# A graph layer on one core: narrower weights matmuls, and joining matmuls split over two column halves of the TensorE array

## The chip, the core and the metric

The kernel runs on 1 core of one Trainium2 chip, as one launch. The metric is the device time of one execution in microseconds (us), as the median of several runs. Before the change it is 4091.91 us, the median of 3 runs (4090.44 to 4092.78).

## What is computed

One equivariant graph layer over 12,500 nodes and 400,000 edges, then a residual and a layer norm. The edges are sorted by their destination `dst`. Cut to what matters:

```
h      = [s @ lin1_ws, v @ lin1_wv] * a            per node, 160 numbers (64 scalars, 32 vectors)
hid    = silu(edge_scalars @ fc_w1)                per edge, 64
w      = hid @ fc_w2                               per edge, 224 weights in 5 parts
es, ev = h[edge_src]                               gather, 160 numbers per edge
mid    = products of w, es/ev and the 4 edge attributes
agg    = segment_sum(mid, edge_dst)                per node
out    = gate(sc(x) + agg @ lin2);  x = layernorm(x + out)
```

## The kernel before

**Setup** (`setup_block`, first 100 us): `h` is computed and stored to HBM as `h_table`, weights and edge columns are loaded, and nine conditions on the sorted edges are counted. If all hold, the fast path runs; it is the one that is timed.

**The main loop** (`edge_block`) works on tiles of 128 edges. There are 3125 real tiles, four to a quad, so 782 quads; eight quads make a round, with 97 full rounds and a last one of six quads. For every quad:

- GpSimd (POOL) issues four indirect DMAs, one per tile (`gather`, L666): each fetches the 128 rows of `h_table` that the tile's edges name into `rows`, which has room for eight quads. Before every second quad it waits until TensorE has summed an older one.
- TensorE computes the edge weights, `weights` (L1006): two matmuls, each with a stationary 128x128 block of `hid` (two tiles' hidden values, one in the upper and one in the lower 64 rows) and the moving matrix `m.fc2`. `fc2` holds the 224 columns of `fc_w2` twice, at columns 0 and 256, for the upper and the lower rows; the columns from 224 to 255 are zero. So one matmul gives both tiles' weights, in 480 columns of which 32 are a gap.
- Every second quad it also makes the next hidden values, `hidden` (L997, 512 columns).
- VectorE (DVE) waits for the weights and the gathered rows and forms the products `prod`, 14 blocks of 32 columns, 448 in all (L533 four times, L543, L544); then `shifts` (L864) and, for the next quad, the one-hot matrix `hot` (L838, every second quad) and `sel` (L852).
- TensorE sums a quad's tiles, `sum_tiles` (L1013): four matmuls, one for each tile, each on its own 32 columns of the array (`tile_position=(0, 32*j)`), 448 columns wide, into `pst`.
- ScalarE (ACT) copies `pst` to `tsum` (L739). TensorE joins the four tiles' sums, `combine` (L1021 and, with the quad before, L1023): a 128x128 matrix of shifts times `tsum`, 448 columns, into `psg`. Its 128 output rows are four groups of 32, one for each value of k; of group k only the five blocks that `picked` names are used (160 of the 448 columns), which ACT copies out to `aggsb` (L715) and stores to `agg_table` by a DMA (L734).

Once per round, a block of 128 nodes is finished: SP loads its sums and inputs (L592 to L595) after the quad that completes them is stored; TensorE turns them (L1030, L1036) and multiplies by the layer's weights (L1045), ACT and DVE apply gates, residual and norm, SP stores the rows.

All engines work in orders written out by hand, synchronised by counters. TensorE's order in a quad q is: weights of q+1; hidden, every second quad; a piece of the node block in some quads; `combine` of q-1; `sum_tiles` of q. After the last quad two more node blocks follow, each of which needs stores of the last quads.

Of the kernel before, what the change touches and what calls it, by code (L numbers as in the profile page):

```python
# [10 lines left out]
ACT = mybir.ActivationFunctionType  # L11
# [3 lines left out]
P = 128  # L15
N, E = 12500, 400000
S, V, HID = 64, 32, 64
F = S + 3 * V
SO = S + V
WN = 2 * S + 3 * V  # L20
PW = 14 * V
K4 = 4
AW = F
# [7 lines left out]
W = 32  # L31
# [6 lines left out]
PRING = 4  # L38
# [21 lines left out]
B5X, B4Z, B2A, B5Y, B2B, B4X, B5Z, B4Y, B3X, B1A = 0, 1, 2, 3, 4, 5, 6, 8, 9, 12  # L60
PICK = [(B3X, 1), (B2A, 1), (B5X, 2), (B5X, 1)]

CHUNKS = K4 * F // P

C_W = HID ** -0.5 * 16.0 ** -0.5
# [31 lines left out]
def picked(prod, k):  # L97

    first, step = PICK[k]
    if step == 1:  # L100
        return prod[:, V * first:V * (first + 5)]
    return prod[:, V * first:V * (first + 5 * step)].rearrange("p (b s c) -> p b s c", s=step, c=V)[:, :, 0, :]


def setup_block(nc, io, m):
# [316 lines left out]
def edge_block(nc, io, m):  # L422

    with ExitStack() as ctx:
        def sb(name, shape, dt=F32):
            return ctx.enter_context(nc.sbuf_tensor(name, shape, dt))

        def sem(name):
            return ctx.enter_context(nc.semaphore(name))

        es, es_loaded = m.es, m.es_loaded
        hid = sb("hid", [P, 2 * CH])
# [2 lines left out]
        prod = sb("prod", [P, PRING, QT, PW])  # L435
        hot = sb("hot", [P, 2, 2 * QT, W8])
        sel = sb("sel", [P, PRING, QT, K4, W8])
        tsum = sb("tsum", [P, 2, PW])
        shifts = sb("shifts", [P, PRING, 2, K4, W])
        aggsb = sb("aggsb", [P, 2, AW])  # L440

# [3 lines left out]
        xv = sb("nxv", [3 * V, P])  # L445
        turned = sb("turned", [P, CHUNKS, P])
        act_s = sb("act_s", [P, S])
# [11 lines left out]
        before = sb("before", [P, P])  # L459
# [6 lines left out]
        psw = [ctx.enter_context(nc.psum_tensor(f"psw{b}", [P, QT, 256], F32)) for b in range(2)]  # L466
        psx = ctx.enter_context(nc.psum_tensor("psx", [P, 2 * CH], F32))
        pst = [ctx.enter_context(nc.psum_tensor(f"pst_e{b}", [P, 512], F32)) for b in range(2)]
        psg = ctx.enter_context(nc.psum_tensor("psg", [P, 512], F32))
# [13 lines left out]
        tsum_copied = sem("tsum_copied")  # L483
# [205 lines left out]
        def _(act):  # L689
# [19 lines left out]
            def copy_out(q, i, b, free):  # L709
                act.wait_ge(quad_summed, q + 1)  # L710
                if free:
                    act.wait_ge(agg_stored[b], 16 * i)
                for k in range(K4):
                    r = slice(W * k, W * k + W)
                    ins = nc.scalar.activation(aggsb[r, b, :], picked(psg[r, :], k), ACT.Copy)  # L715
                ins.then_inc(agg_copied, 1)

            bases = [act.alloc_register(f"base{u}") for u in range(RING)]
# [17 lines left out]

            def copy_tiles(q, b):
                act.wait_ge(tiles_summed, q + 1)
                nc.scalar.activation(tsum[:, b, :], pst[b][:, 0:PW], ACT.Copy).then_inc(tsum_copied, 1)  # L739

            def node_copy(k, width, bufs):
                act.wait_ge(n_turned, 2 * k + 1)
# [65 lines left out]
            with act.Else():  # L808
                for q in range(E4_PIECES):
                    load_edges(q)  # L810
                with act.Fori(0, TILES) as t:
# [4 lines left out]
                    for h, bank in enumerate(pst):  # L816
                        ins = nc.scalar.activation(gsum[:, 2 * AW * h:2 * AW * h + 2 * AW], bank[:, 0:2 * AW], ACT.Copy)
# [173 lines left out]
        def _(pe):  # L991
# [7 lines left out]
            def weights(r, b):  # L999

                if b == 0:
                    pe.wait_ge(hid_ready, r + 1)
                for c in range(2):
                    both = psw[b][:, 2 * c:2 * c + 2, :].rearrange("p t w -> p (t w)")
                    at = CH * b + P * c
                    ins = nc.tensor.matmul(both[:, 0:256 + WN], hid[:, at:at + P], m.fc2[:], start=True, stop=True)  # L1006
                ins.then_inc(w_ready, 1)

            def sum_tiles(q, b):
# [7 lines left out]
            def combine(q, b, before):  # L1017

                pe.wait_ge(tsum_copied, q + 1)
                pe.wait_ge(shifts_ready, q + 1)  # L1020
                ins = nc.tensor.matmul(psg[:, 0:PW], shifts[:, q % PRING, 0, :, :], tsum[:, b, :], start=True, stop=not before)  # L1021
                if before:
                    ins = nc.tensor.matmul(psg[:, 0:PW], shifts[:, q % PRING, 1, :, :], tsum[:, 1 - b, :], start=False, stop=True)  # L1023
                ins.then_inc(quad_summed, 1)

            def node_turn(k, width, bufs, c, landed):
# [12 lines left out]
            def node_lin(k, width, bufs):  # L1039
                pe.wait_ge(n_freed, 3 * k + 2)  # L1040
                both, outs, outv = (bufs.lin[0:width, x:y] for x, y in ((0, 2 * SO), (0, SO), (SO, 2 * SO)))
                steps = [(both, bufs.turned[:, n, 0:width], m.w5[:, n, :]) for n in range(CHUNKS)]
                steps += [(outs, bufs.xs[:, 0:width], m.mscs[:]), (outv, bufs.xv[:, 0:width], m.mscv[:])]
# [46 lines left out]
            with pe.Else():  # L1090
                with pe.Fori(0, QUADS) as q:
                    for u in range(QT):
                        t = q * QT + u
# [5 lines left out]
                        for k in range(K4):  # L1099
                            at = AW * (k % 2)  # L1100
                            ins = nc.tensor.matmul(pst[k // 2][:, at:at + AW], gsel[:, k, :], picked(prod[:, 0, 0, :], k),
                                                   start=True, stop=True, skip_group_check=True)
# [15 lines left out]
def build(nc, io):  # L1118

    with ExitStack() as ctx:  # L1120
        def sb(name, shape, dt=F32):
            return ctx.enter_context(nc.sbuf_tensor(name, shape, dt))

        m = Shared()
        m.h = nc.dram_tensor("h_table", (N, F), F32).ap()
        m.agg = nc.dram_tensor("agg_table", (AGG_ROWS, K4 * AW), F32).ap()
        m.src = sb("src_cols", [P, TILES], I32)
        m.dst = sb("dst_cols", [P, TILES], I32)
        m.local = sb("dst_in_window", [P, TILES])
        m.e4 = sb("e4_cols", [P, TILES, K4])  # L1130
        m.base = sb("window_base", [1, QUADS], I32)
        m.off = sb("tile_offset", [P, QUADS, 2])
        m.misses = sb("misses", [1, 1], I32)
        m.a = sb("a_cols", [P, NBLK])
        m.ahalf = sb("a_half", [P, NBLK])
        m.ident = sb("ident", [P, P])
        m.earlier = sb("earlier", [P, P])
        m.win = sb("win", [P, W])
        m.shift = sb("shift", [P, K4, W])
        m.spare = sb("spare", [P, 1], I32)  # L1140
        m.fc1 = sb("fc1", [P, P])
        m.fc2 = sb("fc2", [P, 256 + WN])
        m.mscs = sb("mscs", [S, SO])
        m.mscv = sb("mscv", [3 * V, 3 * V])
        m.w5 = sb("w5", [P, CHUNKS, 2 * SO])
        m.es = sb("es", [P, 2 * CH])
        m.es_loaded = ctx.enter_context(nc.semaphore("es_loaded"))
        setup_block(nc, io, m)
        edge_block(nc, io, m)
# [38 lines left out]
```

## Time and profile before

| | |
|---|---|
| median of 3 runs | 4091.91 us |
| profiled execution, span from first to last instruction | 4084.7 us |
| PE (TensorE) busy | 4015.6 us, 98% |
| POOL (GpSimd) busy | 2991.5 us, 73% |
| DVE / ACT busy | 59% / 50% |
| granted TensorE clock, mean over the span | 0.997 of full speed |
| DMA | 125 GB/s in the mean |

The profiled execution is told by its span; its own time outside it is not listed, and the runs' median lies 7.2 us above the span. An fp32 matmul stands in the trace as two records (so 782 quads with two weights matmuls each are 3128 records of L1006), each with its own weight load (PEld). Ends of matmul records are modelled and overlap the next; the distance from one start to the next is the time that a matmul takes in a stream. "issue" is idle time in which the engine waited for nothing that the profile shows.

### The profile page before, as it was taken

How to read it: one execution, taken by the hardware profiler on the slowest of the kernel's cores; microseconds unless marked ns; L12 is line 12 of the kernel's file. 1: busy time of each engine (PE TensorE's matmuls, PEld its weight loads, DVE VectorE, ACT ScalarE, POOL GpSimd, SP SyncE). 2: the span in 40 equal slices, each digit the busy share in tenths (PEclk: the TensorE clock that was granted, in tenths of full speed). 3: DMA queues.
4: the chain of work that ended last, by engine and by line, in shares of the span. 5: the costliest groups of instructions: out<-in, count | busy, mean ns of one | idle time of the engine just before them, and what ended most of it. 6: DMA issues, size and time to landing. Idle time of an engine off the chain costs nothing.

```text
span 4084.7 us, 58263 instructions
## 1 busy us (share of the span) xinstructions
PE 4015.6 (98%) x15455; PEld 1721.3 (42%) x15455; DVE 2428.8 (59%) x7621; ACT 2022.3 (50%) x5178; POOL 2991.5 (73%) x3136
## 2 busy tenths in 40 slices
PE   8999999999999999999999999999999999999998
PEld 6344444444444444444444444444444444444443
DVE  4556665665666666655666566655566666665654
ACT  3345455554545554555455554545454545455554
POOL 0777777777777777777777777777777777777774
PEclk9999999999999999999999999999999999999999
DMA  7544444444444444444444444444444444444443
GB/s 219 158 126 120 124 124 120 124 120 124 122 124 121 124 120 124 120 126 120 123 123 121 124 120 124 122 124 119 124 120 124 120 124 120 124 119 127 120 125 89
DMA packets 395275, 510.13 MB, mean 125 GB/s; under 512 B 71267, under 2 KB 277808, under 8 KB 394580
## 3 DMA queue, kind: packets, MB, share of 16 engines
q0 software_dynamic: 150000, 256.20, 25.3%
q10 hardware_dynamic: 175802, 180.62, 14.9%
q1 hardware_dynamic: 69162, 69.75, 5.8%
q8 instruction: 124, 2.03, 0.2%
q14 instruction: 187, 1.53, 0.1%
HBM read 426.23 MB, written 80.06 MB: 124 GB/s over the span
## 4 chain that ended last, share of the span: by engine, by line
POOL 68%; issue 22%; PE 6%; DMA 1%; DVE 1%; ACT 0%; SPq 0%; POOLq 0%; ACTq 0%; DVEq 0%
POOL rows L666 68%; PE psw L1006 2%; PE pst_e L1013 1%; PE psg L1023 1%; PE psg L1021 1%; DMA rows<-h_table,src_cols 1%; PE psx L997 1%; DVE prod L533 0%; PE psx L1045 0%; DMA agg_table<-aggsb 0%; PE psw L1045 0%; DMA rows<-in_xT 0%; DMA nxv<-in_xT 0%; DVE prod L544 0%; ACT aggsb L715 0%
## 5 line engine op out<-in xcount | busy, mean ns | idle before, releaser
L666 POOL DMA_INDIRECT rows<-h_table,src_cols x3125 | 2990.0, 957 | 1052.7 <-issue 1050.2
L533 DVE TENSOR_TENSOR prod<-psw,rows 128x384 f32<-128x384 f32 (+2 forms) x3128 | 1212.0, 449 | 1552.4 <-DMA rows<-h_table,src_cols 1534.7
L1006 PE MATMUL psw<-fc,hid 128*128 128x480 f32 x3128 | 1471.8, 593 | 0.7 <-ACT hid L705 0.7
L715 ACT ACTIVATE aggsb<-psg 32x160 f32<-32x160 f32 x3128 | 920.7, 294 | 793.5 <-PE psg L1023 764.0
L1006 PEld LDWEIGHTS psw<-fc,hid 128*128 128x128 f32 x3128 | 531.2, 189 | 908.7 <-issue 905.7
L1013 PE MATMUL pst_e<-prod,sel 128*32 128x448 f32 x6256 | 750.7, 552 | 36.2 <-DVE prod L544 35.3
L1021 PE MATMUL psg<-tsum,shifts 128*128 128x448 f32 x1564 | 719.1, 541 | 0.0
L1023 PE MATMUL psg<-tsum,shifts 128*128 128x448 f32 x1562 | 715.3, 540 | 0.0
L705 ACT ACTIVATE hid<-psx 128x512 f32<-128x512 f32 x391 | 233.4, 597 | 537.0 <-PE psx L997 536.0
L739 ACT ACTIVATE tsum<-pst_e 128x448 f32<-128x448 f32 x782 | 424.8, 543 | 42.3 <-PE pst_e L1013 23.0
L1023 PEld LDWEIGHTS psg<-tsum,shifts 128*128 128x128 f32 x1562 | 297.1, 190 | 290.5 <-issue 290.5
L997 PE MATMUL psx<-es,fc 128*128 128x512 f32 x782 | 400.4, 593 | 4.2 <-issue 4.2
L1021 PEld LDWEIGHTS psg<-tsum,shifts 128*128 128x128 f32 x1564 | 274.7, 190 | 255.4 <-issue 255.4
L1013 PEld LDWEIGHTS pst_e<-prod,sel 128*32 128x32 f32 x6256 | 123.1, 108 | 550.9 <-issue 327.1
L864 DVE TENSOR_TENSOR shifts<-shift,tile_offset 128x256 f32<-128x256 f32 x782 | 323.7, 414 | 0.0
L543 DVE TENSOR_TENSOR prod<-psw,rows 128x256 f32<-128x256 f32 x782 | 322.2, 412 | 0.0
L544 DVE TENSOR_TENSOR prod<-psw,rows 128x256 f32<-128x256 f32 x782 | 321.7, 411 | 0.0
L852 DVE TENSOR_TENSOR sel<-hot,e_cols 128x128 f32<-128x128 f32 x782 | 224.0, 286 | 13.4
L997 PEld LDWEIGHTS psx<-es,fc 128*128 128x128 f32 x782 | 148.8, 190 | 170.3 <-issue 170.3
L754 ACT ACTIVATE act_s<-psx,a_cols 128x64 f32<-128x64 f32 x95 | 29.8, 313 | 327.1 <-PE psx L1045 327.1
L1045 PEld LDWEIGHTS psx<-w,turned 128*128 128x128 f32 x960 | 161.2, 190 | 41.1 <-issue 41.1
L705 ACT ACT_TABLE_LOAD x95 | 121.9, 1283 | 105.5 <-PE psw L1006 98.3
(142 smaller groups left out, 1302.4 us busy)
## 6 DMA issues: line engine op xcount, KB each, us to landing
es<-in_esP ACTq DMA_DIRECT2D x391, 256.0 KB
agg_table<-aggsb ACTq DMA_DIRECT2D x782, 80.0 KB
rows<-h_table,src_cols POOLq DMA_INDIRECT x3125
nag<-agg_table SPq DMA_DIRECT2D x96, 320.0 KB
h_table<-hrow ACTq DMA_DIRECT2D x24, 320.0 KB, 3.2
nxr<-in_x SPq DMA_DIRECT2D x96, 80.0 KB
out<-yn SPq DMA_DIRECT2D x95, 80.0 KB
xa<-in_xT SPq DMA_DIRECT2D x24, 256.0 KB, 2.6
```

Of the source, the lines that this page charges most:

```text
L533: return nc.vector.tensor_tensor(out, w_part, ev, ALU.mult)
L543: nc.vector.tensor_tensor(w2, w[:, :, 0:S].rearrange(halves, c=V), vec[:, :, 0:S].rearrange(halves, c=V), ALU.mult)
L666: nc.gpsimd.indirect_dma_start(out=rows[:, u * QT + j, :], out_offset=None, in_=m.h, in_offset=bass.IndirectOffsetOnAxis(ap=m.src[:, t:t + ...
L705: nc.scalar.activation(hid[:], psx[:], ACT.Silu, scale=HID ** -0.5).then_inc(hid_ready, 1)
L715: ins = nc.scalar.activation(aggsb[r, b, :], picked(psg[r, :], k), ACT.Copy)
L739: nc.scalar.activation(tsum[:, b, :], pst[b][:, 0:PW], ACT.Copy).then_inc(tsum_copied, 1)
L864: nc.vector.tensor_tensor(shifts[:, q % PRING, :, :, :].rearrange("p h k n -> p h (k n)"), m.shift[:].rearrange("p k n -> p (k n)").unsque ...
L997: nc.tensor.matmul(psx[:], m.fc1[:], es[:], start=True, stop=True).then_inc(hid_summed, 1)
L1006: ins = nc.tensor.matmul(both[:, 0:256 + WN], hid[:, at:at + P], m.fc2[:], start=True, stop=True)
L1013: ins = nc.tensor.matmul(pst[b][W * j:W * j + W, 0:PW], sel[:, q % PRING, j, :, :], prod[:, q % PRING, j, :], start=True, stop=True, tile_ ...
L1021: ins = nc.tensor.matmul(psg[:, 0:PW], shifts[:, q % PRING, 0, :, :], tsum[:, b, :], start=True, stop=not before)
L1023: ins = nc.tensor.matmul(psg[:, 0:PW], shifts[:, q % PRING, 1, :, :], tsum[:, 1 - b, :], start=False, stop=True)
```

## The change

Two edits, both of TensorE's matmuls.

1. `weights`: the moving matrix becomes 128x512 with a view of two pieces of 224 columns, and the output goes to the same two pieces of the bank, so that 448 columns are streamed and the gap of 32 is left out.
2. `combine`: each joining matmul of 128 output rows and 448 columns becomes two of 64 output rows: one on the lower 64 columns of the array (`tile_position=(0, 0)`, k = 0 and 1) that streams two pieces of 160 columns, and one on the upper 64 (`tile_position=(0, 64)`, k = 2 and 3) that streams columns 0 to 287. Each half lists only columns that its k use. `joined` tells ACT's copy where k's 160 columns now lie. `tsum` grows to 512 columns, so that the view of two pieces is within it.

```diff
+LOW_AT = V * PICK[1][0]
+LOW_STEP = V * (PICK[0][0] - PICK[1][0])
+HIGH = V * (PICK[2][0] + 5 * PICK[2][1] - 1)
...
+def joined(sums, k):
+
+    if k < 2:
+        return sums[:, AW * (1 - k):AW * (2 - k)]
+    return picked(sums, k)
...
-        tsum = sb("tsum", [P, 2, PW])
+        tsum = sb("tsum", [P, 2, 512])
...
-                    ins = nc.scalar.activation(aggsb[r, b, :], picked(psg[r, :], k), ACT.Copy)
+                    ins = nc.scalar.activation(aggsb[r, b, :], joined(psg[r, :], k), ACT.Copy)
...
-                    both = psw[b][:, 2 * c:2 * c + 2, :].rearrange("p t w -> p (t w)")
                     at = CH * b + P * c
-                    ins = nc.tensor.matmul(both[:, 0:256 + WN], hid[:, at:at + P], m.fc2[:], start=True, stop=True)
+                    ins = nc.tensor.matmul(psw[b][:, 2 * c:2 * c + 2, 0:WN], hid[:, at:at + P],
+                                           m.fc2[:].rearrange("p (t w) -> p t w", t=2)[:, :, 0:WN], start=True, stop=True)
...
-                ins = nc.tensor.matmul(psg[:, 0:PW], shifts[:, q % PRING, 0, :, :], tsum[:, b, :], start=True, stop=not before)
-                if before:
-                    ins = nc.tensor.matmul(psg[:, 0:PW], shifts[:, q % PRING, 1, :, :], tsum[:, 1 - b, :], start=False, stop=True)
+                for h in range(1 + before):
+                    sums = tsum[:, b ^ h, :]
+                    low = sums[:, LOW_AT:LOW_AT + 2 * LOW_STEP].rearrange("p (s c) -> p s c", s=2)[:, :, 0:AW]
+                    nc.tensor.matmul(psg[0:2 * W, 0:2 * AW].rearrange("p (s c) -> p s c", s=2), shifts[:, q % PRING, h, 0:2, :], low,
+                                     start=(h == 0), stop=(h == before), tile_position=(0, 0))
+                    ins = nc.tensor.matmul(psg[2 * W:P, 0:HIGH], shifts[:, q % PRING, h, 2:K4, :], sums[:, 0:HIGH],
+                                           start=(h == 0), stop=(h == before), tile_position=(0, 2 * W))
...
-        m.fc2 = sb("fc2", [P, 256 + WN])
+        m.fc2 = sb("fc2", [P, 2 * 256])
```

The orders of ACT, DVE, POOL and SP stay as they are. TensorE's order of steps stays too; what one `combine` issues is different. Here it is in the last round, before (L1006 is `weights`, L997 `hidden`, L1021 and L1023 `combine`, L1013 `sum_tiles`, L1045 the node block's product):

```order
L1006 MATMUL psw<-fc,hid 128x480 x2
L997 MATMUL psx<-es,fc 128x512
L1021 MATMUL psg<-tsum,shifts 128x448
L1023 MATMUL psg<-tsum,shifts 128x448
L1013 MATMUL pst_e<-prod,sel 32x448 x4
```

The same quad after the change (L1017 is `weights`, L1009 `hidden`, L1036 and L1038 the lower and the upper half of `combine`, L1025 `sum_tiles`):

```order
L1017 MATMUL psw<-fc,hid 128x2x224 x2
L1009 MATMUL psx<-es,fc 128x512
L1036 MATMUL psg<-tsum,shifts 64x320
L1038 MATMUL psg<-tsum,shifts 64x288
L1036 MATMUL psg<-tsum,shifts 64x320
L1038 MATMUL psg<-tsum,shifts 64x288
L1025 MATMUL pst_e<-prod,sel 32x448 x4
```

Two matmuls of 448 columns have become four of 320 and 288 in turn, and the weights' 480 columns two pieces of 224. At the very end of the main loop, before (L1030 turns a node block's sums, L1036 their last fifth):

```order
L1013 MATMUL pst_e<-prod,sel 32x448 x4
L1030 MATMUL psw<-ident,rows 128x128 x4
L1021 MATMUL psg<-tsum,shifts 128x448
L1023 MATMUL psg<-tsum,shifts 128x448
L1036 MATMUL psw<-ident,rows 128x128
```

And after (L1046 and L1052 are those two steps now):

```order
L1025 MATMUL pst_e<-prod,sel 32x448 x4
L1046 MATMUL psw<-ident,rows 128x128 x4
L1036 MATMUL psg<-tsum,shifts 64x320
L1038 MATMUL psg<-tsum,shifts 64x288
L1036 MATMUL psg<-tsum,shifts 64x320
L1038 MATMUL psg<-tsum,shifts 64x288
L1052 MATMUL psw<-ident,rows 128x128
```

The last `combine` still stands behind the turning of a node block that has to be loaded first.

## Rows read from the trace of the kernel before

**Rows 1.** The page, busy time by engine (us, share of the span, instructions).
```profile
PE 4015.6 (98%) x15455; PEld 1721.3 (42%) x15455; DVE 2428.8 (59%) x7621; ACT 2022.3 (50%) x5178; POOL 2991.5 (73%) x3136
```
**Rows 2.** The page, chain of work that ended last, by engine.
```profile
POOL 68%; issue 22%; PE 6%; DMA 1%; DVE 1%; ACT 0%; SPq 0%; POOLq 0%; ACTq 0%; DVEq 0%
```
**Rows 3.** Who waited for whom: us in total, times, longest us.
```profile
DVE prod L533 <- DMA rows<-h_table,src_cols: 1534.7, 766, 6.2
POOL rows L666 <- issue: 1050.2, 3117, 101.0
...
DVE prod L533 <- PE psw L1006: 16.9, 6, 3.8
...
POOL rows L666 <- PE pst_e L1013: 2.4, 8, 0.3
```
**Rows 4.** Line L666: ns min/median/max and first to last start; its group (mean ns).
```profile
L666 POOL DMA_INDIRECT rows<-h_table,src_cols x3125: 942/946/1197, 103.2 to 4043.9; - x196
...
L666 POOL DMA_INDIRECT rows<-h_table,src_cols x3125 | 2990.0, 957 | 1052.7 <-issue 1050.2 <-PE pst_e L1013 2.4
```
**Rows 5.** Timeline of PE: start, us, engine, line, operation, count.
```profile
3987.97 0.96 PE L1013 MATMUL pst_e<-prod,sel 128*32 128x448 f32 x8
...
4022.93 0.96 PE L1013 MATMUL pst_e<-prod,sel 128*32 128x448 f32 x8
4023.82 1.88 PE L1006 MATMUL psw<-fc,hid 128*128 128x480 f32 x4
4025.53 1.02 PE L997 MATMUL psx<-es,fc 128*128 128x512 f32 x2
4026.39 0.92 PE L1021 MATMUL psg<-tsum,shifts 128*128 128x448 f32 x2
4027.14 0.92 PE L1023 MATMUL psg<-tsum,shifts 128*128 128x448 f32 x2
4027.99 0.96 PE L1013 MATMUL pst_e<-prod,sel 128*32 128x448 f32 x8
```
**Rows 6.** Timeline of DVE and POOL beside it.
```profile
4026.73 0.41 DVE L544 TENSOR_TENSOR prod<-psw,rows 128x256 f32<-128x256 f32 x1
...
4027.24 1.06 POOL L666 DMA_INDIRECT rows<-h_table,src_cols  x1 [0.30 <-issue]
4027.40 0.28 DVE L852 TENSOR_TENSOR sel<-hot,e_cols 128x128 f32<-128x128 f32 x1
...
4028.60 0.95 POOL L666 DMA_INDIRECT rows<-h_table,src_cols  x1 [0.30 <-issue]
```
**Rows 7.** The chain that ended last, from 4030 us on: start, us, what.
```profile
4033.16 0.78 PE psg L1021 x2
4033.94 0.77 PE psg L1023 x2
...
4036.34 3.29 DMA agg_table<-aggsb
...
4041.20 3.41 DMA nxv<-in_xT
...
4044.75 0.63 PE psx L1030 x4
...
4050.44 0.77 PE psg L1023 x2
...
4052.78 2.74 DMA agg_table<-aggsb
...
4060.27 1.18 PE psg L1021 x2
4061.45 1.51 PE psg L1023 x2
...
4072.80 4.60 PE psw L1045 x14
```
**Rows 8.** Stretches: us, busy by engine, granted TensorE clock, DMA share, GB/s.
```profile
4044.00:4060.00 16.00, 12.74 (x62) 6.22 (x63) 7.28 (x25) 6.76 (x20) 0.81 (x1) 1.00 0.23 62
4060.10:4063.80 3.70, 3.06 (x7) 1.09 (x5) 0.00 (x0) 1.39 (x4) 0.00 (x0) 0.55 0.00 0
```

More of the change, by code:

```diff
@@ L61 @@
 PICK = [(B3X, 1), (B2A, 1), (B5X, 2), (B5X, 1)]
+LOW_AT = V * PICK[1][0]
+LOW_STEP = V * (PICK[0][0] - PICK[1][0])
+HIGH = V * (PICK[2][0] + 5 * PICK[2][1] - 1)
+assert LOW_STEP >= AW and HIGH >= V * (PICK[3][0] + 5 * PICK[3][1])
 CHUNKS = K4 * F // P
@@ L738, in copy_tiles @@
                 act.wait_ge(tiles_summed, q + 1)
-                nc.scalar.activation(tsum[:, b, :], pst[b][:, 0:PW], ACT.Copy).then_inc(tsum_copied, 1)
+                nc.scalar.activation(tsum[:, b, 0:PW], pst[b][:, 0:PW], ACT.Copy).then_inc(tsum_copied, 1)
             def node_copy(k, width, bufs):
```

## The prediction, made before the changed kernel ran

> **What bounds the kernel now.** The busy table comes first, and it misleads: TensorE is busy 98% of the span and POOL 73% [rows 1], so TensorE looks like the bound. The chain of work that ended last says otherwise: 68% of it is POOL and 22% is "issue", 6% is PE [rows 2]. The waits say why. POOL's 3125 gathers had one idle stretch of 101 us before the first; otherwise their idle time is "issue" that recurs 3117 times, and TensorE held them up for 2.4 us in all [rows 3]. One gather takes 0.946 us in the median, 0.957 in the mean [rows 4], and 0.30 us lies before each [rows 6]. The first starts at 103.2 and the last at 4043.9 [rows 4], so 3124 steps take 3940.7 us: 1.261 us each, 40.37 us for a round of 32. POOL runs that series without a pause that anyone else causes, and it alone fills 96% of the span. DVE follows it: it waited for gathered rows before 766 of 782 quads, for weights six times [rows 3].
>
> TensorE is a close second. In its timeline near the end it runs a whole round (the summing at 3987.97 to the summing eight quads later at 4027.99) without an idle mark, in 40.02 us [rows 5]. That is 0.35 us per round, or 0.044 us per quad, below POOL. So two engines run at nearly one pace; the change takes work from the one that is not the bound.
>
> **What the change removes and adds per quad.** Durations are distances from start to start in the timeline of PE [rows 5]. Two records of 448 columns (L1021) take 0.75 us, two of 512 (L997) 0.86: both 0.84 ns per column and record.
>
> *Weights:* four records of 480 columns take 1.71 us, that is 1.61 for the columns and 0.10 more. 32 columns fewer in four records: **-0.11 us**. That the output becomes two pieces I cost at nothing here; the rival below prices it.
>
> *Joining:* four records of 448 columns, 1.50 us, become eight records, four of 320 on one half of the array and four of 288 on the other. Do the halves run side by side? `sum_tiles` answers: its eight records of 448 columns on four column strips take 0.89 us; one after another they would take 3.0. So I take the halves as concurrent: four times 320 columns, 1.07 us. There is a new cost: TensorE changes from the whole array to column halves and then to quarters, where it went from the whole to quarters directly. The rows show what such a change costs: L1023 takes 0.10 us more than L1021 when `sum_tiles` follows, `sum_tiles` takes 0.14 more than its two layers of 448 columns, and the weights behind it 0.10. The entry into quarters exists in both versions. For the new entry into halves I take 0.10 and half of the 0.10 that the weights lose, 0.15 in all, since half as many weight columns are loaded. Joining becomes 1.22 us: **-0.28 us**. The ends for the new entry: 0 (it hides), so -0.43; or all three surcharges again, 0.34, so -0.09.
>
> Together -0.39 us per quad, and a round of TensorE takes 40.02 - 8 x 0.39 = 36.9 us against POOL's 40.37.
>
> **What of it reaches the end.** In the loop, nothing that I can name. POOL waits for nobody, DVE waits for POOL, and a faster TensorE waits 3.5 us more per round for the products. Does the clock fall in these new pauses, each under a microsecond? From 4044 to 4060 us TensorE is busy 12.74 of 16 us, 80%, and the granted clock is 1.00 (2.4 GHz) [rows 8]; 36.9 of 40.37 is denser. I expect 2.4 GHz throughout. ACT's copies keep their shapes, and what is loaded and stored stays the same.
>
> After the last gathers the chain does go through TensorE, and there the saving counts [rows 7]. I walk it:
> 1. At 4027.99 TensorE starts to sum a quad whose products ended at 4026.73 + 0.41 = 4027.14 [rows 5, 6]. It is 0.85 us late, because it has no slack to catch up. With slack I leave it 0.05: -0.8.
> 2. The weights and the joining behind it: -0.11 and -0.28. So the store that starts at 4036.34 starts 1.2 us earlier, and with it the loads for a node block (from 4041.20) and its turning (4044.75).
> 3. Then a joining, weights and another joining, up to the store at 4052.78: -0.28 - 0.11 - 0.28 = -0.67. The loads and the next turning follow.
> 4. The last joining takes 1.18 + 1.51 = 2.69 us, with the clock at 0.55 in that stretch [rows 8]: scaled from 1.50 to 2.69, it saves 0.5.
>
> The sum: -0.8 - 0.39 - 0.67 - 0.5 = **-2.4 us**, and a span of 4084.7 - 2.4 = 4082.3. The ends of the entry cost move this to between -1.6 and -3.0. The profiled execution is known by its span; the median of the runs is 7.2 us above, so I forecast **4089.5 us**. The clock after 4060 us is a further unknown: the last block's product takes 4.60 us at the low level (1.2 GHz) on the chain; at 2.4 GHz it would take about half, so another pattern there is worth up to 2 us either way.
>
> **The unknown that sets the range.** Gathers are not all alike. The mean lies 11 ns above the median [rows 4]: 3125 x 11 ns = 34 us in all. One such gather, of 1.06 us, has DVE's `sel` (L852) starting inside it; its neighbour without, 0.95 [rows 6]. `sel` follows the products, and these the landing of the rows. TensorE's earlier steps move ACT's loads of edge data and its stores by about that 0.85 us against the gathers, which can move that landing, and so where `sel` falls. The ends: no gather is disturbed, -34 us; all 782 `sel` cost 0.11 us each, 86 in place of 34, +52. I take no change, since POOL and DVE themselves keep their order and lengths, and allow a third of the 34 us, 11, to either side.
>
> **Rivals.**
>
> *TensorE was the bound after all.* Then 782 x 0.39 = 305 us would go: 3787 us. For it speaks the 98%; against it the 2.4 us that POOL waited and the constant 0.30 us before each gather. Chance 0.02.
>
> *The gathers are disturbed less.* The place is L666, the price 10 to 34 us: about 4070. For it: landing times can move. Against it: nothing in the change aims there. Chance 0.11.
>
> *The gathers are disturbed more,* the same mechanism with the other sign, 11 to 52 us: about 4105. ACT's edge load moves forward into the landing of other rows. Chance 0.10.
>
> *TensorE becomes the bound.* This decides as soon as a quad costs TensorE more than POOL's 5.046 us, so if joining takes over 1.50 + 0.11 + 0.044 = 1.65 us. If the halves ran one after another they would take 4 x 0.268 + 4 x 0.241 + 0.15 = 2.19 us; a quad would take 5.00 - 0.11 + 0.69 = 5.58 us, and 782 quads 420 us more than now: 4510. Against it stands the 0.89 us of `sum_tiles` [rows 5]. Chance 0.03.
>
> *The output in two pieces slows the weights.* No row shows such a matmul at the full clock. With the joining at 1.22 us, a quad leaves 5.046 - 4.61 = 0.43 us, so the four weights records would have to take over 1.93 us in place of 1.50, 29% more per column, before it counts. At half the pace they take 3.0: a quad takes 6.11, and the time is about 4920. Chance 0.02; two pieces of 224 columns have one break. The Trainium skill states the rule behind this rival (PSUM — Partial Sum Buffer, "Specifications (TRN2)"): any access pattern that isn't contiguous slows matmuls significantly. By that rule the first edit would be a loss; the rows here neither bear it out nor refute it.
>
> *The change does not do what it says,* say the views stream as many columns as before. Then the time is 4090 to 4092; this can't be told from the forecast by time, and is counted with it.
>
> **How the numbers follow.** A measurement of this kernel can tell about 0.2% from no change, 8.2 us: 4083.7 to 4100.1. The forecast, with the gathers' disturbance within that of today by some 8 us, has the rest, 0.72, and all of it counts as the same. Faster: 0.02 + 0.11 = 0.13. Slower: 0.10 + 0.03 + 0.02 = 0.15. The range takes the forecast with 11 us for the gathers and 1 to 2 for the tail: 4077 to 4103. Outside lie the far rivals and the outer parts of the disturbed gathers, together under 2 in 10.
>
> **What would show it right or wrong.** Right: L666 still has a mean near 957 ns, and its last start lies within 11 us of 4043.9; DVE waits for rows in most quads; the two records of a half lie 0.27 us apart, the joining takes about 1.2 us from start to start; TensorE's pauses before `sum_tiles`, for `prod`, grow to some 3 us a round, its busy share falls to 90 to 96%, and the granted clock stays at 1.00 in the loop. Wrong: POOL waits for `pst_e` by more than a few us (TensorE is the bound); the halves' records stand one behind the other; the weights' records are over 0.48 us apart; or the mean of L666 moves by more than 3 ns, which is 10 us, while all the rest fits: then the steps of TensorE were right and the term left at zero was not.

## The result: 0.29% slower, with TensorE faster by what was forecast

The changed kernel takes 4103.91 us (median of 9 runs, 4100.16 to 4106.95) against 4092.52 us for the kernel before in the same comparison: a ratio of 1.0029, 95% interval 1.002 to 1.0038, or 11.4 us more. One of the nine runs of before took 8463.75 us; it is left out of the ratio. The forecast was 4089.5 us, and the range ended at 4103.

The profiled execution after the change spans 4101.8 us and is the one of 4103.91 us, 2.1 us longer than its span. Before, the span was 4084.7; if the same 2.1 belongs to it, that execution took 4086.8 us, 5.7 below its median. So the two profiles lie 17.1 us apart and the medians 11.4.

**TensorE did what was forecast.** The page's busy line, and PE's timeline over one quad (start, us, engine, line, operation, count):

```profile
PE 3763.6 (92%) x18581; PEld 1596.2 (39%) x18581; DVE 2429.2 (59%) x7621; ACT 2022.4 (49%) x5178; POOL 3012.4 (73%) x3136
```
```profile
2006.40 1.77 PE L1017 MATMUL psw<-fc,hid 128*128 128x448 f32 x4
2008.01 1.02 PE L1009 MATMUL psx<-es,fc 128*128 128x512 f32 x2
2008.96 0.48 PE L1036 MATMUL psg<-tsum,shifts 128*64 128x320 f32 x1
2008.96 0.70 PE L1038 MATMUL psg<-tsum,shifts 128*64 128x288 f32 x2
2009.28 0.43 PE L1036 MATMUL psg<-tsum,shifts 128*64 128x320 f32 x1
2009.50 0.41 PE L1038 MATMUL psg<-tsum,shifts 128*64 128x288 f32 x1
2009.55 0.43 PE L1036 MATMUL psg<-tsum,shifts 128*64 128x320 f32 x1
2009.74 0.41 PE L1038 MATMUL psg<-tsum,shifts 128*64 128x288 f32 x1
2009.82 0.43 PE L1036 MATMUL psg<-tsum,shifts 128*64 128x320 f32 x1
2010.18 0.96 PE L1025 MATMUL pst_e<-prod,sel 128*32 128x448 f32 x8
```

Weights to hidden is 1.61 us (before 1.71 [rows 5]). The lower half's records start 0.27 us apart (the first two 0.32), and the upper half's run beside them. Joining to summing is 2010.18 - 2008.96 = 1.22 us, and the hidden matmul ahead takes 0.95 in place of 0.86, the entry into column halves: 1.31 us where L1021 to L1013 took 1.60. So -0.10 and -0.29 per quad, for a forecast of -0.11 and -0.28.

**POOL did not.** Line L678 is the gather (before: L666, [rows 4]; ns min/median/max, then first and last start), with its group (busy us, mean ns):

```profile
L678 POOL DMA_INDIRECT rows<-h_table,src_cols x3125: 942/946/1203, 103.2 to 4064.9; - x196
```
```profile
L678 POOL DMA_INDIRECT rows<-h_table,src_cols x3125 | 3010.9, 963 | 1052.8 <-issue 1029.9 <-PE pst_e L1025 22.9
```

The median gather is what it was, 946 ns, and the idle time between gathers is the same to 0.1 us (1052.8 and 1052.7). The mean rose from 957 to 963 ns: busy 3010.9 - 2990.0 = 20.9 us more, and the last gather starts 21.0 us later. The 22.9 us now booked on `pst_e` are the same 0.30 us gaps under another name: no gap between two gathers is longer than 0.35 us in either kernel. Behind the last gather's start the span lasts 36.9 us where it lasted 40.8. The sum closes: 21.0 - 3.9 = 17.1 us, all of the difference between the spans. So the question is what makes some gathers longer.

**Where a long gather comes from.** DVE and POOL in the changed kernel, cut to the gathers, the steps of DVE that read two SBUF operands, and one product, which reads one from PSUM and one from SBUF (start, us, engine, line; [idle before]):

```profile
1638.98 0.41 DVE L556 TENSOR_TENSOR prod<-psw,rows 128x256 f32<-128x256 f32 x1
1639.02 0.95 POOL L678 DMA_INDIRECT rows<-h_table,src_cols  x1 [0.30 <-issue]
1639.31 0.41 DVE L876 TENSOR_TENSOR shifts<-shift,tile_offset 128x256 f32<-128x256 f32 x1
...
1640.27 0.95 POOL L678 DMA_INDIRECT rows<-h_table,src_cols  x1 [0.30 <-issue]
```
```profile
1654.10 0.41 DVE L876 TENSOR_TENSOR shifts<-shift,tile_offset 128x256 f32<-128x256 f32 x1
1654.16 1.17 POOL L678 DMA_INDIRECT rows<-h_table,src_cols  x1 [0.30 <-issue]
1654.43 0.29 DVE L864 TENSOR_TENSOR sel<-hot,e_cols 128x128 f32<-128x128 f32 x1
...
1659.16 0.41 DVE L876 TENSOR_TENSOR shifts<-shift,tile_offset 128x256 f32<-128x256 f32 x1
1659.39 1.01 POOL L678 DMA_INDIRECT rows<-h_table,src_cols  x1 [0.30 <-issue]
```

A `shifts` that starts inside a gather (1639.31) costs the gather nothing. One that starts in the pause ahead of a gather and is still running when it begins costs what is left of it, less some 0.12 us: started 0.06 us ahead it has 0.35 us left and the gather takes 1.17, 0.22 more than 0.95; started 0.23 us ahead it has 0.18 left and the gather takes 1.01. A product that runs as a gather begins costs it nothing: of the 1065 gathers of the changed kernel that began under one, none took over 0.96 us; the 485 that began under `shifts` took 1.05 us in the mean. Over the whole trace, the quads whose `shifts` starts 0.96 to 1.24 us after a gather's start (the end of POOL's period of 1.25 us) number 340 before and 472 after; the gathers that follow those carry 31 of the 36 us by which gathers exceed 946 ns before, and 51 of the 57 us after. Outside that stretch, `shifts` is followed by 4 us in each kernel. By the quad's number, the stretch holds 273 even and 67 odd quads before, 289 and 183 after: those that came in are odd ones.

`shifts` begins 2.13 us after the first product in both kernels, and the first product begins when the rows land. What moved is the landing. Counted from both timelines: ACT issues the next edge data (L693 before, L705 after) in the median 0.98 us ahead of the end of an odd quad's last gather before the change, 1.62 us ahead of it after. The rows of odd quads land 2.20 us after that end before, 2.10 after, in the median; within 1.9 us land 12% of the odd quads before and 41% after. A landing of 1.7 us, which most even quads have in both kernels, puts `shifts` right into the costly stretch. A faster TensorE, earlier edge loads, better landings, and therefore more collisions with the engine that bounds the kernel: that is the theory which the experiments test.

**The clock moved too.** Stretches of the changed kernel (us, busy by engine, granted clock, DMA share, GB/s):

```profile
2433.00:2441.00 8.00, 6.07 (x31) 2.10 (x29) 4.84 (x18) 3.49 (x10) 5.87 (x8) 1.00 0.66 178
2441.80:2445.00 3.20, 3.20 (x8) 1.52 (x5) 2.15 (x7) 0.54 (x1) 2.29 (x4) 0.50 0.29 71
203.00:4000.00 3797.00, 3509.55 (x17496) 1456.05 (x17495) 2275.64 (x7195) 1905.25 (x4861) 2884.94 (x2994) 0.99 0.46 122
```

After a wait of 1.99 us for `prod`, TensorE ran at half speed (1.2 GHz) for a while; between 203 and 4000 us it happened 23 times, and never there in the kernel before. DVE then waits for late weights more often:

```profile
DVE prod L545 <- DMA rows<-h_table,src_cols: 1457.3, 719, 6.3
...
DVE prod L545 <- PE psw L1017: 109.3, 46, 2.9
```

It was 16.9 us in 6 waits [rows 3]. So there is a rival with numbers: the clock's drops cost the time.

### The profile page after: what moved, and what is told of

It reads as the page before. It is cut to its first block, busy times and chain, and to the rows that moved or that the text cites. A ratio compares the mean times of both kernels' runs of the same rounds, so it can differ in the third digit from the quotient of the medians.

```text
span 4101.8 us, 64515 instructions
## 1 busy us (share of the span) xinstructions
PE 3763.6 (92%) x18581; PEld 1596.2 (39%) x18581; DVE 2429.2 (59%) x7621; ACT 2022.4 (49%) x5178; POOL 3012.4 (73%) x3136
## 4 chain that ended last, share of the span: by engine, by line
POOL 58%; issue 19%; PE 12%; DMA 5%; DVE 3%; ACT 0%; SPq 0%; DVEq 0%; POOLq 0%; ACTq 0%
POOL rows L678 58%; DMA rows<-h_table,src_cols 5%; PE psw L1017 4%; PE pst_e L1025 3%; DVE prod L545 2%; PE psx L1009 1%; PE psg L1038 1%; PE psg L1036 1%; DVE prod L556 0%; DVE prod L555 0%; DMA agg_table<-aggsb 0%; PE psx L1061 0%; DMA rows<-in_xT 0%; PE psw L1061 0%; PE psx L1046 0%
## 5 line engine op out<-in xcount | busy, mean ns | idle before, releaser
L678 POOL DMA_INDIRECT rows<-h_table,src_cols x3125 | 3010.9, 963 | 1052.8 <-issue 1029.9
L1017 PE MATMUL psw<-fc,hid 128*128 128x448 f32 x3128 | 1415.2, 576 | 0.7 <-ACT hid L717 0.7
L1025 PE MATMUL pst_e<-prod,sel 128*32 128x448 f32 x6256 | 755.3, 555 | 306.3 <-DVE prod L556 305.4
L1036 PE MATMUL psg<-tsum,shifts 128*64 128x320 f32 x3126 | 1009.0, 445 | 0.0
L1038 PE MATMUL psg<-tsum,shifts 128*64 128x288 f32 x3126 | 926.0, 419 | 0.0
L1017 PEld LDWEIGHTS psw<-fc,hid 128*128 128x128 f32 x3128 | 540.7, 193 | 879.2 <-issue 876.2
L1036 PEld LDWEIGHTS psg<-tsum,shifts 128*64 128x64 f32 x3126 | 363.4, 136 | 432.6 <-issue 360.4
L1038 PEld LDWEIGHTS psg<-tsum,shifts 128*64 128x64 f32 x3126 | 363.5, 136 | 149.3
L1009 PE MATMUL psx<-es,fc 128*128 128x512 f32 x782 | 405.0, 600 | 4.2 <-issue 4.2
L1025 PEld LDWEIGHTS pst_e<-prod,sel 128*32 128x32 f32 x6256 | 123.2, 108 | 715.0 <-DVE prod L556 568.1
L1009 PEld LDWEIGHTS psx<-es,fc 128*128 128x128 f32 x782 | 152.7, 195 | 155.9 <-issue 155.9
```

Of the source, the lines that this page charges most:

```text
L678: nc.gpsimd.indirect_dma_start(out=rows[:, u * QT + j, :], out_offset=None, in_=m.h, in_offset=bass.IndirectOffsetOnAxis(ap=m.src[:, t:t + ...
L1009: nc.tensor.matmul(psx[:], m.fc1[:], es[:], start=True, stop=True).then_inc(hid_summed, 1)
L1017: ins = nc.tensor.matmul(psw[b][:, 2 * c:2 * c + 2, 0:WN], hid[:, at:at + P], m.fc2[:].rearrange("p (t w) -> p t w", t=2)[:, :, 0:WN], sta ...
L1025: ins = nc.tensor.matmul(pst[b][W * j:W * j + W, 0:PW], sel[:, q % PRING, j, :, :], prod[:, q % PRING, j, :], start=True, stop=True, tile_ ...
L1036: nc.tensor.matmul(psg[0:2 * W, 0:2 * AW].rearrange("p (s c) -> p s c", s=2), shifts[:, q % PRING, h, 0:2, :], low, start=(h == 0), stop=( ...
L1038: ins = nc.tensor.matmul(psg[2 * W:P, 0:HIGH], shifts[:, q % PRING, h, 2:K4, :], sums[:, 0:HIGH], start=(h == 0), stop=(h == before), tile ...
```

## The experiments

Theory G: the gathers, disturbed by `shifts` and its like, set the time, and TensorE's pace only moves where these fall. Rival C: the drops of the clock. Rival H: the column halves cost time by themselves. Times are medians of the run and of the kernel before on the same chip; the ratio has its 95% interval. Chips differ: before is 4087.2, 4088.7, 4099.7 and 4087.4 us in the four groups below.

**Group one (before: 4087.2 us).**

*The first edit alone.*

```diff
-                    ins = nc.tensor.matmul(both[:, 0:256 + WN], hid[:, at:at + P], m.fc2[:], start=True, stop=True)
+                    ins = nc.tensor.matmul(psw[b][:, 2 * c:2 * c + 2, 0:WN], hid[:, at:at + P],
+                                           m.fc2[:].rearrange("p (t w) -> p t w", t=2)[:, :, 0:WN], start=True, stop=True)
```


> Only the first edit (448 columns for the weights; joining stays one full-array matmul of 448 columns). Theory G (gathers): the 12 us come from POOL, whose gathers are disturbed more often by DVE's two-input steps (shifts, sel), because TensorE runs earlier, ACT's edge load with it, and the rows of odd quads land earlier. With -0.11 us per quad TensorE gets a quarter of the slack, and still most of its lateness of about 1 us goes: mean of a gather 958 to 962 ns, time 4093 to 4102. Rival C (clock): the pauses of TensorE let the clock drop in short stretches and late weights hold up DVE; few pauses here, so 4088 to 4092 with a mean of 957. Rival H (the column halves cost time by themselves): 4088 to 4092.

Measured: 4096.13 us, ratio 1.0022 (1.0012 to 1.0031). Mean gather 961 ns, clock 0.998, 425 quads in the costly stretch.

*The second edit alone.*

```diff
-                ins = nc.tensor.matmul(psg[:, 0:PW], shifts[:, q % PRING, 0, :, :], tsum[:, b, :], start=True, stop=not before)
+                for h in range(1 + before):
...
```


> Only the second edit (joining in two column halves; weights stream 480 columns). Theory G: -0.28 us per quad, nearly all of the lateness gone: mean of a gather 960 to 964 ns, time 4097 to 4106. Rival C: fewer pauses than with both edits, 4092 to 4100, and the gathers' mean does not go with the time. Rival H: the whole loss is here, 4104, and it should be found in TensorE's rows and not in POOL's.

Measured: 4098.36 us, 1.0029 (1.0019 to 1.0039). Mean gather 962 ns, clock 0.991, 462 quads. Either edit alone brings most of the loss, with or without column halves (against H), and the first does it with almost no drop of the clock (against C).

*Both edits, and useless work for TensorE.*

```diff
+                    if c == 0:
+                        nc.tensor.matmul(psw[b][:, 0, 0:WN], hid[:, at:at + P], m.fc2[:, 0:WN], start=True, stop=True)
```


> Both edits, and one more weights matmul of 224 columns per quad that writes the same values (0.375 us by 0.84 ns per column and record), so that TensorE's work per quad is that of before while the column halves stay. Theory G: TensorE is late again, the edge loads move back, gathers' mean back to 956 to 959 ns, time 4088 to 4095. Rival C: pauses gone, clock steady, also about 4092, but then gathers' mean should stay where it is. Rival H: 4104 or more.

Measured: 4088.73 us, 1.0005 (0.9996 to 1.0014), mean gather 958 ns, 352 quads, 89 of them odd; 19% of the odd quads land within 1.9 us. Giving TensorE more to do takes the loss away, and the gathers' mean goes with it (against C).

*Both edits, without hot, sel and shifts in the loop.*

```diff
-                nc.vector.tensor_tensor(
-                    sel[:, q % PRING, :, :, :], ...
-                nc.vector.tensor_tensor(
-                    shifts[:, q % PRING, :, :, :] ...
+                nc.vector.memset(sel[:], 0.01)
+                nc.vector.memset(shifts[:], 0.01)
```


> Both edits, with hot, sel and shifts left out of the loop (filled once with a constant before it, so the sums are not the layer's). Nothing of DVE with two SBUF inputs is left beside the gathers but the node block's few steps. Theory G: gathers' mean 946 to 949 ns, POOL's series 50 us shorter, time 4048 to 4060. Rival C: TensorE's pauses and the clock's drops stay, so the time stays within 5 us of 4104. Rival H: the same, 4100 to 4104.

Measured: 4051.14 us, 0.9914 (0.99 to 0.9927). The clock is 0.993, still with 10 drops in the loop, and the gathers stand at their median:

```profile
L678 POOL DMA_INDIRECT rows<-h_table,src_cols x3125 | 2955.5, 946 | 1052.8 <-issue 1010.1 <-PE pst_e L1013 42.6
```

That is 55 us of gathers less than with both edits. The traces settle rival C for the changed kernel. No gap between its gathers grew, so no drop made POOL wait. The gathers from 8 us before a drop to 20 us behind it lie 17.3 ns above 946 in the mean, all others 17.5, so the drops did not lengthen gathers either. And the 10 drops here leave POOL's series, first to last gather, at 3906.2 us; in the kernel before without these steps (below), which has no drop in the loop, it takes 3905.8.

**Group two (before: 4088.7 us).** Here the same work is put elsewhere.

*Both edits; hot, sel and shifts when the rows have landed, before the products.*

```diff
+                dve.wait_ge(w_ready, q + 1)
+                dve.wait_ge(rows_loaded[u], 16 * (QT * I + tiles))
                 if b == 0:
                     window_hits(I, u)
...
+                vec = rows[:, QT * u:QT * u + QT, :]
+                all_products(prod[:, q % PRING, :, :], psw[b], vec, QT).then_inc(prod_ready, 1)
```


> Both edits; DVE makes hot, sel and shifts of a quad when its rows have landed, before the products, not after the products of the quad before. The same instructions, outputs and lengths; only where they fall in POOL's period of 1.25 us is other: rows land about 1.75 us after the last gather's end, so the block now starts some 0.2 us inside a gather and not in the last 0.25 us before one. Theory G: shifts starts in that last quarter in under 100 of 782 quads, gathers' mean 948 to 954 ns, time 4056 to 4078, which beats both kernels. Rival C (the clock's drops): 4100 to 4106, or more, since the products come 0.7 to 0.95 us later.

Measured: 4071.75 us, 0.9958 (0.9945 to 0.9972). Mean gather 952 ns, 151 quads, where I had named under 100. In this run the clock does cost something. Behind a late landing and a fall of the clock at 3888 us, the four weights records take 3.36 us (granted clock 0.50 from 3890.6 to 3893.6), DVE waits for weights twice, and POOL waits for a summing:

```profile
3890.55 3.36 PE L1017 MATMUL psw<-fc,hid 128*128 128x448 f32 x4
...
3904.09 0.94 POOL L678 DMA_INDIRECT rows<-h_table,src_cols  x1 [2.10 <-PE pst_e L1025]
```

Two such pauses cost POOL 3.3 us in all beyond the usual 0.30 us each.

*The same move in the kernel before.* 

> The same move of hot, sel and shifts, in the kernel before. Theory G: the gathers' mean falls to 948 to 955 ns here too, but TensorE's 40.02 us per round is then level with POOL's 40.1 to 40.2, so less is gained: 4064 to 4084, and the change (this against the run with both edits) is worth 2 to 12 us. Rival C: 4085 to 4092.

Measured: 4070.98 us, 0.996 (0.9946 to 0.9974), mean 952 ns, 140 quads. The two are level: I had expected the change to be worth 2 us or more here. With the collisions alike, it is worth nothing that can be told; the 3.3 us of pauses above, which this run does not have, are part of that.

*Both edits; the edge load behind the copies of the joined sums.*

```diff
-                if following:
-                    load(r + 1)
...
+                    if b == 0 and not (rest and u >= quads - 4):
+                        load(i + 2)
                     copy_tiles(R * RING + u, b)
```


> Both edits; ACT issues the load of the next edge data behind the copies of the joined sums, about 1.2 us later, and nothing else moves. Theory G says that the early load is what lets the rows of odd quads land earlier: the load is then 0.3 us or less before the end of the odd quad's last gather, the rows of odd quads land 2.2 to 2.5 us after it in place of 2.1, shifts starts in the last quarter of POOL's period in 250 to 340 quads in place of 425, gathers' mean 954 to 960 ns, time 4080 to 4096. If the load has no part in it: 4100 to 4107 with a mean of 963.

Measured: 4089.26 us, 1.0002 (0.9993 to 1.0011). Mean gather 959 ns, 398 quads, where I had named 250 to 340; the load is issued 0.72 us ahead of the odd quad's last gather's end (1.62 with both edits; I had named 0.3 or less). Moving one load of ACT, with TensorE as fast as the change makes it, brings the time back to the kernel before. The landing of the odd rows is hardly later in the median (2.14 us; I had named 2.2 to 2.5), so the load's place acts on a part of the quads: 18% of the odd ones land within 1.9 us in place of 41%, and 94 of them stand in the costly stretch in place of 183. Why an earlier load lets rows land earlier, no run shows.

*The kernel before without hot, sel and shifts.* 

> The kernel before, with hot, sel and shifts left out of the loop (filled once with a constant, so the sums are not the layer's); beside the run of both edits without them (4051). Theory G: the gathers' mean is 946 to 947 ns, a round of POOL 40.03 us against TensorE's 40.02, so the two are level and TensorE's own waits begin to count: 4051 to 4062. With the gathers undisturbed the change is then worth 0 to 10 us, and it costs nothing. If the column halves or the clock cost time by themselves, this run is faster than 4048.

Measured: 4053.27 us, 0.9916 (0.9902 to 0.9929). With the gathers undisturbed the change is worth 4053.27 - 4051.14 = 2 us, though the two ran on different chips: the forecast's -2.4 us is about that size, and no loss is left. (In the two profiles the difference lies behind the last gather; the series of gathers is as long in both.)

**Group three (before: 4099.7 us; gathers have a median of 949 ns in two of the three profiles of this chip).**

*Both edits; shifts first when the rows have landed, then hot and sel.* (The edit is that of group two with the order of the three changed.) 

> Both edits; as in the run that makes hot, sel and shifts when the rows have landed, but shifts comes first and then hot and sel, before the products. What costs is shifts (0.41 us) running while a gather begins; it now starts at the landing, which is some 0.1 to 0.6 us inside a gather in most quads, and so ends before the next begins. Theory G: shifts starts in the last quarter of POOL's period in under 90 quads, gathers' mean 948 to 951 ns, time 4056 to 4068, faster than the other order (4071.75). If any of the three steps costs as much as another wherever it falls: 4068 to 4076.

Measured: 4079.52 us, 0.9954 (0.994 to 0.9967). *The same in the kernel before:* 

> The same order of DVE in the kernel before. Theory G: gathers' mean 948 to 951 ns; TensorE at 40.02 us a round is level with POOL, so 4056 to 4074, within 8 us of the run with both edits; the change is then worth between -2 and 8 us, and is no loss any more.

Measured: 4080.11 us, 0.9957 (0.9943 to 0.9971). Both misses: against the kernel before on the same chip this order gains what the other did, not more. With both edits the quads in the costly stretch fell to 92, but now 198 gathers begin under `sel`, where it was 100 with both edits alone, and they take 0.99 us in the mean. In the time, the order of the three makes no difference that can be told.

*Both edits without shifts alone.* 

> Both edits, with only shifts left out of the loop (filled once with a constant, so the sums are not the layer's); hot and sel stay where they were, right behind the products. If shifts at a gather's beginning is what costs, sel and hot now take its place at the products' end: sel with 0.29 us in odd quads, hot and sel in even ones; shorter steps, so shorter delays: gathers' mean 949 to 956 ns, 4056 to 4078. If shifts alone matters: 946 to 948 ns and 4049 to 4054, as without all three.

Measured: 4070.16 us, 0.9926 (0.9913 to 0.994), mean gather 951 ns: most of the gain of leaving all three out, but not all. So `sel` costs too: the 276 gathers that begin under it take 973 ns in the mean, against this run's median of 949. The 86 that begin under `hot` take 952.

**Group four (before: 4087.4 us). The same values with one SBUF operand.**

```diff
-                nc.vector.tensor_tensor(
-                    shifts[:, q % PRING, :, :, :].rearrange("p h k n -> p h (k n)"),
...
+                for h in range(2):
+                    ins = nc.vector.tensor_scalar(
+                        shifts[:, q % PRING, h, :, :].rearrange("p k n -> p (k n)"), m.shift[:].rearrange("p k n -> p (k n)"),
+                        m.off[:, q, h:h + 1], None, ALU.is_equal)
+                ins.then_inc(shifts_ready, 1)
```


> Both edits, DVE's order as it was; shifts (a compare of two SBUF operands, 256 columns, 0.41 us) is written as two compares of 128 columns with a scalar per row, one SBUF operand each. The same values and the same place, behind the products. Theory G with the second SBUF operand as the cause: what is left is hot and sel, as in the run without shifts (ratio 0.993 to the kernel before), so mean of a gather 949 to 955 ns and a ratio of 0.992 to 0.997. If any DVE step at a gather's beginning costs, whatever its operands: mean 958 to 965 ns and a ratio of 1.000 to 1.004, as with both edits alone.

Measured: 4058.45 us, 0.9931 (0.9918 to 0.9945). The gather in this run, and DVE beside it:

```profile
L678 POOL DMA_INDIRECT rows<-h_table,src_cols x3125 | 2964.8, 949 | 1052.7 <-issue 1012.2 <-PE pst_e L1025 40.5
```
```profile
1033.92 0.47 DVE L877 TENSOR_SCALAR shifts<-shift,tile_offset 128x128 f32<-128x128 f32 x2
1034.19 1.02 POOL L678 DMA_INDIRECT rows<-h_table,src_cols  x1 [0.30 <-issue]
...
1645.24 0.48 DVE L877 TENSOR_SCALAR shifts<-shift,tile_offset 128x128 f32<-128x128 f32 x2
1645.46 0.94 POOL L678 DMA_INDIRECT rows<-h_table,src_cols  x1 [0.30 <-issue]
```

`shifts` still begins ahead of gathers and is still running when they begin. At 1645.24 it begins 0.22 us ahead, and the gather takes 0.94 us; before this edit, 0.23 us ahead cost 0.06. 484 quads stand in the costly stretch. The place is the same and most of the price is gone, so it was the collision that cost, and not the place of `shifts` in the order. The price is not gone altogether: at 1034.19 the gather takes 1.02 us. Over the whole trace, a gather that begins 0.08 to 0.14 us after the start of one of these compares is held up (100 of them, 0.98 us in the mean); one that begins under a compare at another time loses 0.01 us at most. With two SBUF operands that stretch reaches from about 0.03 to 0.28 us after the start of `shifts`, and from 0.03 to 0.16 for `sel`, which has 128 columns like each of these compares. So the excess of the gathers that begin under `shifts` falls from 51 us to 4. By `sel` beside the compares, the second operand makes the held stretch longer; how much of the gain is the operand's and how much that of the shorter instruction, no run separates. With the change's two edits this version computes the layer and beats both kernels: 28.9 us under the kernel before on its chip.

## Why the prediction was wrong

**The bound was right.** POOL's series of gathers sets the time; TensorE's 98% was no bound. After the change POOL waits for nobody, and the whole difference of the spans is POOL's series and the tail.

**TensorE's terms were right.** Weights -0.10 for -0.11, joining -0.29 for -0.28 with the entry at 0.09 ahead of it. The halves run side by side, and the output in two pieces does not slow the weights: 1.61 us is what 448 columns at 0.84 ns give, 1.50, plus the 0.10 that was there before. The Trainium skill's rule in that rival (PSUM — Partial Sum Buffer, "Specifications (TRN2)"), on access patterns that aren't contiguous, is not borne out by two pieces of 224 columns.

**The tail was mis-sized, to the good:** -3.9 us between the profiles for a forecast of -2.4, outside the bounds of -1.6 to -3.0 (the four steps worked out again at their ends give -1.5 and -3.1). The two chains, counted from the last gather's start, tell where. The loads of the next node block start 1.2 us earlier, for a forecast of 1.2, though they now follow DVE's residual and not a joining. From there to the next store it is 0.6 us less, for 0.67. From there to the last store it is 1.3 us less, for 0.5: the last joining took 1.49 us where it took 2.69, at a granted clock of 0.79 where it was 0.55 [rows 8]. What follows, which the prediction left unchanged, took 0.7 us less. So the steps ahead of that held. The rest goes mostly with the clock after the loop, which the prediction had named as a further unknown; that it fell out well was luck. The row of the last joining's stretch (us, busy by engine, granted clock, DMA share, GB/s):

```profile
4079.20:4080.80 1.60, 1.60 (x10) 0.67 (x9) 0.00 (x0) 0.60 (x2) 0.00 (x0) 0.79 0.00 0
```

**The step that failed** is the term left at nothing: "I take no change, since POOL and DVE themselves keep their order and lengths, and allow a third of the 34 us, 11, to either side." The term measured +20.9 us between the two profiles; by the medians, 11.4 us more with a tail 3.9 us shorter, it is some 15. TensorE's steps fitted and the gathers' mean moved by more than 3 ns, which is the last of the prediction's signs of being wrong. The rival that the gathers are disturbed more had the mechanism, at 0.10, and its price of 11 to 52 us held; it even named the edge load. What I got wrong is the weight of that rival against no change. I read one long gather, at 4027.24, beside the `sel` that starts inside it and took the collision for something that falls anywhere by chance, so that a shift in time would be neutral. What ran when that gather began was `shifts`:

```profile
4027.06 0.41 DVE L864 TENSOR_TENSOR shifts<-shift,tile_offset 128x256 f32<-128x256 f32 x1
```

The trace of before could have told better: a gather suffers only when it begins under such a step, what costs most is `shifts`, not `sel`, and the odd quads, whose rows landed late behind the edge load, were mostly kept out of that stretch by that lateness (67 of 391). With the edge load moved forward 183 were in it.

The Trainium skill has the rule that I left out (SBUF — State Buffer, "Who interferes with whom"): a DVE instruction with two SBUF inputs contends with a GpSimd instruction that reads SBUF. The runs agree: `shifts` with two SBUF operands made gathers of up to 1.20 us, products with one from PSUM made none over 0.96, and with a one-operand form at the same place the mean gather fell from 963 to 949 ns. The Trainium skill says on the same page ("Summary: rules for kernel authors") that the second to issue blocks until the first is done. The gather of 1.17 us agrees, since it is held for most of what is left of `shifts`. The other way round the trace does not: a `shifts` that starts 0.08 us or more inside a gather takes its usual 0.41 us, as at 1639.31.

**The clock** was forecast at 2.4 GHz throughout, from a stretch 80% busy; it fell 23 times in the loop, after pauses like the one of 1.99 us. That was wrong. It cost the changed kernel nothing that the gathers show. In three of the experiments with both edits, the two that make `hot`, `sel` and `shifts` when the rows have landed and the one with the late edge load, pauses of POOL of 3.3, 3.7 and 1.8 us in all stand 13 to 24 us behind such drops.

## What to carry to other kernels

Where one engine issues a fixed series and everything else follows it, look at what makes single members of the series longer, and at where in its period the other engines' steps begin: work taken off an engine that is not the bound changes that phase, and the phase can cost more than the work was worth. Before moving such steps in time, ask for a form of them that collides less; here a compare with a per-row scalar in place of a second operand was worth more than either matmul edit. To test a suspected phase effect, give the faster engine useless work. If the time comes back, look whether the single members of the series come back with it, since the work may have undone something else too; here the gathers' mean did, 963 to 958 ns.

## What the runs showed that was not expected

- A gather's issue is held up only at its beginning: `shifts` started 0.06 us ahead of it made it 1.17 us long and 0.23 us ahead 1.01, while steps that begin inside a gather leave it at 0.95.
- With the one-operand compares it is sometimes DVE that is held up: the 68 compares that begin 0.46 to 0.56 us inside a gather take 0.45 us in the mean, where 0.28 is usual. The two-operand `shifts` takes its usual 0.41 to 0.42 us there.
- Slower can be faster: an extra matmul of 224 columns per quad took the kernel from a ratio of 1.0029 to 1.0005.
- The granted TensorE clock fell to 0.50 (1.2 GHz) for short stretches in a loop in which TensorE is 92% busy by the page.
- Two column halves of the array run four records of 320 and four of 288 columns in 1.22 us, and the entry into them costs 0.09 us in the matmul ahead.
